# Attention core loop: scores as fp32 products on four row strips in one run per half, wider products with V, one bank for the output product

## The edit

The scores are now plain fp32 products of 32 rows of q and k each, without a split into high and low parts: 16 products (four groups, four strips of rows) in one run at s = 0 and one at s = 4, into four banks. The steps that made low parts of q and k and the zeroed block layout of k are gone, and k is transposed and evicted once a sequence. The products with V run at s = 2 and s = 6, four products of 512 columns each. The output product does its first half of the columns and then the second, in one bank. The normalised rows and the update use one bank, in two turns each. The loads change their order accordingly.

```diff
-        qhi = sb("qhi", [P, 2, 4, T], F32R); qlo = sb("qlo", [P, 2, 4, T], F32R)
-        khi = sb("khi", [P, 2, 4, T], F32R); klo = sb("klo", [P, 2, 4, T], F32R)
+        qT = sb("qT", [P, 2, 4, T]); kT = sb("kT", [P, 2, T])
         ohi = sb("ohi", [P, L], F32R); olo = sb("olo", [P, L], F32R)
         mask = sb("mask", [P, T]); whT = sb("whT", [P, T], F32R); whlo = sb("whlo", [P, T], F32R); wh = sb("wh", [P, E, R])
...
-        B_S, B_PT, B_PV, B_O, B_X = 0, 2, 3, 4, 6
+        B_S, B_PT, B_PV, B_O, B_X = 0, 4, 5, 6, 7
...
-        UNITS = [(half, 4 * part + kk) for part in range(2) for half in range(2) for kk in range(4)]
-        AT = [0, 3, 5, 7, 8, 10, 12, 14, 16]
+        UNITS = [(half, kc) for half in range(2) for kc in range(KC)]
+        AT = [0, 2, 4, 4, 6, 8, 10, 12, 16]
...
                 def maxima(i, g):
-                    dve.wait_ge(s_sc, i * NG + g + 1)
-                    tile = ps[:, B_S + g % 2, :].rearrange("p (h k) -> p h k", k=T)
+                    dve.wait_ge(s_sc, 2 * i + g // 4 + 1)
+                    tile = ps[:, B_S + g % 4, :].rearrange("p (h k) -> p h k", k=T)
...
-                def low_q(i, j, bank):
-                    dve.wait_ge(s_qe, 2 * i + j + 1)
-                    V.tensor_tensor(qlo[:, j, :, :].rearrange("p g t -> p (g t)"), ps[:, B_X + bank, :],
-                                    qhi[:, j, :, :].rearrange("p g t -> p (g t)").bitcast(F32), ALU.subtract).then_inc(s_ql, 1)
-
-                def low_k(i, j, bank):
-                    dve.wait_ge(s_ke, 2 * i + j + 1)
-                    for jj in range(4):
-                        rows = slice(32 * jj, 32 * jj + 32)
-                        last = V.scalar_tensor_tensor(klo[rows, j, jj, :], ps[rows, B_X + bank, P:2 * P], -SCALE, khi[rows, j, jj, :].bitcast(F32),
-                                                      ALU.mult, ALU.subtract)
-                    last.then_inc(s_kl, 1)
...
-                    V.tensor_tensor(h3[:, bass.ds(c, 1), w], ps[:, B_O + half, :], h0[:, w], ALU.add).then_inc(s_res, 1)
+                    V.tensor_tensor(h3[:, bass.ds(c, 1), w], ps[:, B_O, :], h0[:, w], ALU.add).then_inc(s_res, 1)
...
+                        if s % 4 == 0 and z.has(s, 1):
+                            sums(i, s)
+                        if s == 0 and z.lora:
+                            residual(i - 2, 1)
                         if z.core:
                             maxima(i, s)
                         if z.first and s > 4:
                             low_up(s - 1)
                         if s == 6 and z.lora:
-                            low_wh(i, z.ahead)
-                        if s == 6 and z.ahead:
-                            low_k(i + 1, 0, 0)
-                        if z.has(s, 1):
+                            low_wh(i)
+                        if s % 4 and z.has(s, 1):
                             sums(i, s)
                         if s == 0 and z.lora:
-                            residual(i - 2, 1)
                             stats(i)
-                        if s == 1 and z.core:
-                            low_q(i, 1, 0)
-                            low_k(i, 1, 1)
                         if s == 1 and z.lora:
                             normalise(i)
                         if s == 3 and z.wo:
                             low_output(i - 1, 1)
                         if s == 4 and z.lora:
                             choose(i)
-                        if s == 5 and z.ahead:
-                            low_q(i + 1, 0, 1)
-                        if s == 6 and z.wo:
+                        if s == 5 and z.wo:
                             residual(i - 1, 0)
                         if s == 7 and z.core:
                             low_output(i, 0)
                         if s == 7 and z.lora:
                             finish(i)
...
-                def transpose_q(i, j, bank):
+                def transpose_q(i, j):
                     pe.wait_ge(d_qk[j], 32 * i + 32)
                     for gi in range(4):
-                        last = nc.tensor.transpose(ps[:, B_X + bank, gi * P:(gi + 1) * P], q[:, j, gi * P:(gi + 1) * P], ident[:, :])
+                        last = nc.tensor.transpose(ps[:, B_PV, gi * P:(gi + 1) * P], q[:, j, gi * P:(gi + 1) * P], ident[:, :])
                     last.then_inc(s_tq, 1)
 
-                def transpose_k(i, j, bank):
-                    nc.tensor.transpose(ps[:, B_X + bank, P:2 * P], k[:, j, :], ident[:, :]).then_inc(s_tk, 1)
-
-                def scores(i, g):
-                    if g % 4 == 0:
-                        pe.wait_ge(s_ql, 2 * i + g // 4 + 1)
-                        pe.wait_ge(s_kl, 2 * i + g // 4 + 1)
-                    wait(pe, s_exp, i, NG, g - 1)
-                    out = ps[:, B_S + g % 2, :]
-                    qh, ql = qhi[:, g // 4, g % 4, :], qlo[:, g // 4, g % 4, :]
-                    kh, kl = (a[:, g // 4, :, :].rearrange("p j t -> p (j t)") for a in (khi, klo))
-                    M(out, qh, kh, start=True, stop=False)
-                    M(out, qh, kl, start=False, stop=False)
-                    M(out, ql, kh, start=False, stop=True).then_inc(s_sc, 1)
+                def transpose_k(i):
+                    pe.wait_ge(d_qk[1], 32 * i + 32)
+                    pe.wait_ge(s_qe, 2 * i + 1)
+                    for j in range(2):
+                        last = nc.tensor.transpose(ps[:, B_PV, j * P:(j + 1) * P], k[:, j, :], ident[:, :])
+                    last.then_inc(s_tk, 1)
+
+                def scores(i, h):
+
+                    pe.wait_ge(s_ke, i + 1)
+                    pe.wait_ge(s_qe, 2 * i + h + 1)
+                    wait(pe, s_exp, i, NG, 4 * h)
+                    for gi in range(4):
+                        for jj in range(4):
+                            rows = slice(32 * jj, 32 * jj + 32)
+                            last = M(ps[:, B_S + jj, gi * T:(gi + 1) * T], qT[rows, h, gi, :], kT[rows, h, :], start=True, stop=True)
+                    last.then_inc(s_sc, 1)
 
                 def probsT(i, s):
                     n = i * NG + s - 2
...
                         last = nc.tensor.transpose(ps[:, B_PT, j * T:(j + 1) * T], pr[:, s % 2, j, :], ident[:, :])
                     last.then_inc(s_pt, 1)
 
-                def values(i, s):
-                    half = (s // 4 + 1) % 2
-                    if s % 4 == 0:
-                        pe.wait_ge(d_v[half], 16 * i + (16 if s else 0))
-                        wait(pe, s_olo, i, 2, 0 if s else -1)
+                def values(i, s, core, ahead):
+
+                    half = 0 if s == 6 else 1
+                    pe.wait_ge(d_v[half], 16 * i + (0 if half else 16))
+                    if half and core:
+                        pe.wait_ge(s_qe, 2 * i + 2)
+                    elif half:
+                        pe.wait_ge(s_olo, 2 * i - 1)
+                    elif ahead:
+                        pe.wait_ge(s_ke, i + 2)
+                    else:
+                        pe.wait_ge(s_olo, 2 * i)
                     pe.wait_ge(s_pte, NG * i + s - 2)
-                    for n in range(s - 4, s - 2):
-                        cols = slice((n % 4) * T, (n % 4 + 1) * T)
-                        for jj in range(4):
-                            rows = slice(32 * jj, 32 * jj + 32)
-                            last = M(ps[rows, B_PV, cols], vk[:, half, rows], pT[:, n % 4, jj, :], start=True, stop=True)
+                    for jj in range(4):
+                        rows = slice(32 * jj, 32 * jj + 32)
+                        last = M(ps[rows, B_PV, :], vk[:, half, rows], pT[:, jj, :, :].rearrange("p j t -> p (j t)"), start=True, stop=True)
                     last.then_inc(s_pv, 1)
 
                 def output(i, units):
                     for u in units:
                         half, kc = UNITS[u]
                         if kc == 0:
-                            wait(pe, s_res, i, 2, half - 3)
+                            wait(pe, s_res, i, 2, half - 2)
                         if half == 0 and kc in (0, 4):
                             pe.wait_ge(s_olo, 2 * i - 1 + kc // 4)
                         if u == 0 and isinstance(i, int) and i == 1:
                             pe.wait_ge(s_upl, KC)
-                        out, n, o = ps[:, B_O + half, :], slice(half * 512, half * 512 + 512), slice(kc * T, (kc + 1) * T)
+                        out, n, o = ps[:, B_O, :], slice(half * 512, half * 512 + 512), slice(kc * T, (kc + 1) * T)
                         M(out, ohi[:, o], wohi[:, kc, n], start=(kc == 0), stop=False)
                         M(out, ohi[:, o], wolo[:, kc, n], start=False, stop=False)
                         last = M(out, olo[:, o], wohi[:, kc, n], start=False, stop=(kc == KC - 1))
-                        if u == 7:
+                        if u == 11:
                             last.then_inc(s_wa, 1)
                         if kc == KC - 1:
                             last.then_inc(s_wo, 1)
...
```

(182 more changed lines are left out.)

## What the kernel has to compute

```python
h = s4d(x)                                   # [16, 128, 1024]
h = h + attention(layernorm(h), Wq, Wk, Wv, Wo)
h = h + lora_ffn(layernorm(h), route_w, A, Bw)
h = h + autocorrelation(layernorm(h))
h = h + fourier_ffn(layernorm(h), ...)

def attention(x, Wq, Wk, Wv, Wo):            # 32 heads of 32, 8 heads of k and v, T = 128
    q, k = rope(x @ Wq), rope(x @ Wk); v = x @ Wv
    att = q . k / sqrt(32), causal           # 4 query heads to each key head
    return (softmax(att) @ v) @ Wo

def lora_ffn(x, route_w, A, Bw):             # 8 experts, rank 16, the best one per token
    w = one_hot(argmax(x @ route_w.T)) * max(x @ route_w.T)
    return (w * (x @ A)) @ Bw
```

## Where the time went without the edit

| | before |
|---|---|
| median of 3 runs | 1376.27 us (1371.51 to 1376.31) |
| profiled execution, its own time | 1369.33 us |
| its span | 1367.3 us |
| granted TensorE clock, mean | 0.94 |
| PE busy | 1216.6 us (89%) |
| DVE busy | 864.9 us (63%) |
| ACT busy | 592.0 us (43%) |
| POOL busy | 483.7 us (35%) |
| stretch 600 to 640 us, in the core loop: PE, DVE, ACT, POOL busy | 38.92, 29.56, 28.13, 12.21 of 40 us |

### One profiled run, no edit

How to read it: one execution, slowest core, us unless ns; L and a number is a source line. 1 busy time by engine, 2 the same in 40 slices (tenths; PEclk the granted TensorE clock), 3 DMA queues, 4 the chain that set the end, 5 groups by cost and what they waited for, 6 DMA issues and landing times. The chain is left out here.

```text
span 1367.3 us, 20159 instructions
## 1 busy us (share of the span) xinstructions
PE 1216.6 (89%) x6587; PEld 929.0 (68%) x6587; DVE 864.9 (63%) x1849; ACT 592.0 (43%) x1839; POOL 483.7 (35%) x517
## 2 busy tenths in 40 slices
PE   3878999999999279999999999999478995799998
PEld 2456778888888157777777777777334443688887
DVE  7427664776773467777777777775567844744442
ACT  4435334344420377776777676775022323000000
POOL 2316333444542123222333223332377743222220
PEclk9858999999999699999999999999669998799999
DMA  6732322222225611111111111110320000011111
GB/s 151 280 104 93 111 93 101 92 100 101 91 87 144 137 49 41 41 49 38 48 55 39 38 48 40 39 46 18 106 63 0 1 1 1 31 46 46 46 46 46
DMA packets 84974, 92.60 MB, mean 68 GB/s; under 512 B 26626, under 2 KB 61956, under 8 KB 84788
## 3 DMA queue, kind: packets, MB, share of 16 engines
q1 hardware_dynamic: 84916, 91.87, 21.7%
HBM read 58.30 MB, written 33.55 MB: 67 GB/s over the span
## 5 line engine op out<-in xcount | busy, mean ns | idle before, releaser
L812 POOL TENSOR_TENSOR pr<-pr,rsum 128x512 f32<-128x512 f32 x128 | 133.4, 1042 | 312.3 <-DVE rsum L845 312.3
L1170 ACT ACTIVATE pr<-ps,mx 128x128 f32<-128x128 f32 x512 | 181.5, 378 | 11.9 <-DVE mx L840 11.8
L533 PE MATMUL ps<-whi,xhi 128*128 128x512 f32 x384 | 152.6, 397 | 0.6 <-DVE xlo L331 0.6
L534 PE MATMUL ps<-wlo,xhi 128*128 128x512 f32 x384 | 150.4, 392 | 0.0
L535 PE MATMUL ps<-whi,xlo 128*128 128x512 f32 x384 | 150.4, 392 | 0.0
L838 DVE TENSOR_TENSOR ps<-ps,mask 128x512 f32<-128x512 f32 x128 | 89.4, 699 | 86.8 <-PE ps L1003 86.2
L242 POOL TENSOR_TENSOR qkv<-qkv,rp 128x512 f32<-128x512 f32 (+1 forms) x48 | 65.7, 1369 | 190.3 <-DVE rp L354 189.5
L1164 ACT ACTIVATE pT<-ps 128x512 f32<-128x512 f32 x128 | 77.2, 603 | 123.9 <-PE ps L1010 123.3
L1170 ACT ACTIVATION_READ_ACCUMULATOR pr<-ps,mx 128x1 f32 x512 | 111.4, 218 | 0.0
L1036 PE MATMUL ps<-wohi,ohi 128*128 128x512 f32 x256 | 101.5, 396 | 2.7 <-DVE uplo L864 1.6
L1758 PE MATMUL ps<-weffhi,xhi 128*128 128x512 f32 x256 | 102.0, 399 | 1.4 <-DVE xlo L1700 1.4
(11 more groups left out here) (282 smaller groups left out, 2773.8 us busy)
## 6 DMA issues: line engine op xcount, KB each, us to landing
qkv_out<-qkv SPq DMA_DIRECT2D x48, 256.0 KB, 2.0
s4d_out<-ST SPq DMA_DIRECT2D x16, 512.0 KB, 3.2
x<-s4d_out SPq DMA_DIRECT2D x16, 512.0 KB, 3.2
q<-qkv_out SPq DMA_DIRECT2D x32, 256.0 KB, 2.5
h<-s4d_out SPq DMA_DIRECT2D x16, 512.0 KB, 4.0
out<-work SPq DMA_DIRECT2D x16, 512.0 KB, 2.6
basis<-in_basis SPq DMA_DIRECT2D x8, 512.0 KB, 3.7
wb<-in_L_ffn_W_base SPq DMA_DIRECT2D x8, 512.0 KB, 4.3
```

The lines of the kernel that those rows point to most:

```text
L533: M(out, xhi[:, k, :], whi[:, k, n], start=(k == 0), stop=False)
L534: M(out, xhi[:, k, :], wlo[:, k, n], start=False, stop=False)
L812: G.tensor_tensor(tile, tile, rsum[:, (s - 1) % 2, :].unsqueeze(2).to_broadcast([P, 4, T]), ALU.mult).then_inc(s_pn, 1)
L1170: last = A(pr[:, g % 2, j, :], ps[:, B_S + g % 2, j * T:(j + 1) * T], ACT.Exp, bias=mx[:, g % 2, j:j + 1], scale=-1.0, accum_out=rsum[:, g ...
```

## Timing with the edit

The kernel now needs 2.6% more time.

| | before | after |
|---|---|---|
| median | 1376.29 us (1371.51 to 1376.58, 4 runs) | 1408.26 us (1404.06 to 1417.82, 4 runs) |
| ratio to before | | 1.0265, 95% interval 1.0227 to 1.0304 |
| profiled execution: time, span | 1369.33, 1367.3 us | 1410.04, 1408.2 us |
| one step at the full clock | 29.63 us | 31.56 us |
| 13 steps, from the third sequence's transpose of the second half of q to the last one's | 385.6 us | 419.4 us |

What follows compares the result with a forecast made beforehand. It took TensorE as the bound: 24.5 us of work plus 7.5 of waits gave a step of about 32 us, 2.4 more, +35 us over 14 to 15 steps. It predicted 1407 us, range 1352 to 1450.

Steps and rivals of the forecast that it cites:

- the score bursts: Score products on four strips: each half of the heads, 32 instructions, takes 1.2 us, 2.4 a step, as a lower bound.
- TensorE's own work: TensorE's work in one step of the core loop, without waits: falls to about 24.5 us.
- marked as a risk: Score products: stationary blocks now 128 columns wide instead of 32, so 1.2 us a burst is a lower bound.
- named terms: TensorE per step: scores cost 6.2 us before and 2.4 after; the V product gains about 0.5.
- the V product: Product with V on TensorE: gains about 0.5 us.
- four places: Waits of TensorE in a step: one for the output bank's residual, three around the normalised rows' bank, 7.5 us.
- the residual of the only output bank: Second half of the step: the output product's second half waits for VectorE's residual, TensorE idle 2.5 to 3 us.
- for the normalised rows: First half of the step: TensorE waits some 1.5 us before the first turn through the one bank.
- the second turn of their bank: First half of the step: TensorE waits 1.4 us before the normalised rows' second turn.
- ahead of the routing product: First half of the step: TensorE waits 1.6 us before the routing product.
- The term for the steps: Core loop: a step of about 32 us, 2.4 more than before, over 14 to 15 steps +35 us.
- The strongest way to the other side: VectorE and ScalarE run ahead, half the waits vanish: step 28 us, kernel near 1352 us; faster overall given 0.26.

## Review

### Why the prediction was right

The prediction said 1407 us and slower; measured were 1408.26 us. The sign and the mechanism were right; that the size fits to 1 us is in part luck, as the errors below cancel. The main cause of the outcome is the order of the work around two single banks and not the new products. With both reorderings together (the residual earlier on VectorE, the evictions of the normalised rows earlier on ScalarE) and every product kept, the kernel took 0.9997 of the time before instead of 1.0265.

- **TensorE does less.** Predicted: the score bursts cost 1.2 us each, taken from the pace of the strip products of the kernel before, and TensorE's own work falls from 29.6 to 24.5 us a step. The bursts took 1.10 us. That the stationary blocks grew from 32 to 128 columns, which I had marked as a risk, showed no cost. Waits taken off, TensorE's step was 31.56 - 5.6 = 25.9 us, 1.4 more than the 24.5. The prediction's named terms do not give 24.5 either: 29.63 - 6.2 + 2.4 - 0.5 is 25.3, and 24.7 if the 0.7 us of waits in the step before is taken off too. What it lacked is mainly this: behind a wait or a change of kind the first matmul costs TensorE some 0.3 us instead of 0.23. The 6.2 us of the scores held seven such firsts, some 0.6 us, and they passed to the output product, whose 48 matmuls took 11.8 us a step instead of 11.0. The transposes of the normalised rows took 0.2 us more, and the V product gained 0.3 us and not 0.5.
- **The order brings waits.** Predicted: 7.5 us a step at four places. All four were there and no others above 0.2 us: 2.1 us for the residual of the only output bank (predicted 2.5 to 3), 1.1 for the normalised rows (1.5), 1.2 for the second turn of their bank (1.4), 1.3 ahead of the routing product (1.6), together 5.6. Each was sized a little too long, the work a little too short, and that the sum of 32 us a step came near the 31.56 measured is luck: two errors of opposite sign.
- **Both kinds of wait are on the path, but not one for one.** Removing 1.9 us of the residual's wait gave 0.6 us a step, since the scaled probabilities came 1.1 us too late for TensorE in its place (the kernel: 1.0216 of the time before). Removing 2.4 us of the two waits for evictions gave 1.6 (1.0168). Together they gave 2.2 a step.
- **The clock was left out.** The prediction kept TensorE at its full clock and put this at nothing without saying why. Six of 13 steps held a stretch at half of it, 9.3 us. The term for the steps was too large in much the same measure, and that too is luck: 13 steps times 1.9 us is 25 us, not 35. The steps behind the last scores, which have the same turns through the single banks, became 7.5 us longer (49.8 us before, 57.3 after, from the last sequence's transposes of q to the last routing product; TensorE's waits in them rose from 5.7 to 14.7 us, and its granted clock fell from 0.99 to 0.95). The three make 42 us, against 41 between the profiled executions. The prediction's own +35 on a median of 1376 would be 1411; it said 1407 and gave no reason for the 4 us.
- **The strongest way to the other side** was that VectorE and ScalarE would run ahead and half of the waits would vanish. They did not in this order: VectorE idles up to 4.7 us ahead of a burst and starts behind it, and the waits stand in every step at the same place. Two small changes of the order took most of the waits away, so it is the order that kept them.

What stays open: with the two reorderings the 13 steps are 5 us shorter in all than before, which the last steps give back (55.0 us instead of 49.8), and a step still holds 3.2 us of waits, so the work saved by the strip products has not reached the end; whether another order would bring it there was not tried. Nor was the clock tried by itself, without a change of the waits.

TensorE's strips agree with the Trainium skill, "TensorE: Matmul & The Clock Gate", section "Why this matters for your kernels": it says that products over 32 rows which start at different strips run at the same time, with 3.07 times the speed for four of 512 columns. Here, with 128 columns, going round the strips was 2.5 times as fast as taking them in turn (1.10 against 2.75 us); as the order of the output banks changed with it, the strips' own share is not shown.

### What to carry to other kernels

When a product gets cheaper on the engine that is the bound, walk through the new order with the durations of the old trace and list for each engine what it must wait for: here that gave the sign, the four waits and, with some luck, the step within 0.5 us, where the sum of work alone gave the wrong sign. An engine's saved time is only worth what the banks let through: a bank that is emptied by another engine should be emptied by that engine's first free instruction, not behind two others. To test whether a wait is on the path, move the instruction that ends it and look which wait takes its place.

### What the runs showed of the hardware

- Waits of 1.1 to 2.2 us, four in a step of 31.6 us, were enough for TensorE's granted clock to fall to half in six of 13 steps of the changed kernel. Three times it fell behind the wait of 2.2 us, three times behind the waits of 1.1, 1.2 and 1.3 us. Where it fell on the routing product, its matmuls took 3.49 us, and 2.12 at the full clock:

```profile
606.34 3.49 PE L1041 MATMUL ps<-adapt,xT 128*128 128x136 f32 x16 [1.27 <-ACT xT L1125]
...
671.11 2.12 PE L1041 MATMUL ps<-adapt,xT 128*128 128x136 f32 x16 [1.27 <-ACT xT L1125]
```

- The same waits do not lower it in every step: long and short steps mostly alternate, and with one edit the long ones became fewer (two of 13) or stayed (six), with both they vanished. A prediction that puts new waits on TensorE should hold a term for it. (PE is busy 38.92 of 40 us before; 31.2 after in a stretch with one fall of the clock, 33.0 in one without; 34.8 and 36.3 with both edits and no fall.)
- Going round four strips of rows, a product over 32 rows with a stationary block of 128 columns and 128 moving ones cost 34 ns an instruction. That is as little as the V product of the kernel before, which goes round four strips of columns with stationary blocks of 32 columns over 128 rows: 36 ns (0.58 us for 16). With the row strips taken in turn, and the banks with them, it was 86 ns.
